# A head's normalised output: split from its PSUM bank into f16 halves and transposed by DMA, with the output projection three steps behind the scores

## The chip, the core and the metric

The kernel runs on one core of a Trainium2 chip. The metric is the device time of one execution in microseconds (us).

## The reference

```python
xn = layernorm(x)                                  # x is (8, 256, 256)
q, k, v = split(xn @ Wqkv_w.T + Wqkv_b)            # 8 heads of two 128-wide maps; 4 groups of k and v, each for 2 heads
p = softmax(causal(q0 @ k0.T * scale)) - lam * softmax(causal(q1 @ k1.T * scale))
o = p @ v                                          # (8, 256, 8 heads, 256)
o = o * rsqrt(mean(o * o) + EPS) * subln_w * (1 - LAMBDA_INIT)
s = o.reshape(8, 256, 2048) @ out_w.T + out_b
g = silu(moe(xn))                                  # top 2 of 8 experts, FFN 704
return x + s * g
```

## The kernel before

Every product is made in f16 pairs: a value is split into a high half and a low half, and three matmuls (high by high, low by high, high by low; lines 661 to 663) stand for one. The program has a start (layernorm, routing, weight splits), a stage of attention, and a stage of 39 expert tiles that follows it, with a short end.

The attention stage is a loop of 64 heads, 8 batches (b) of 8 heads (j), with n = 8b + j. Each engine runs its own program `step(b, j)` in a fixed, handwritten order, and semaphores tie them together. Step n computes the scores of head n (`score` on PE, `maxima` and `negate` on DVE, `exponentials` on ACT, `combine` on DVE), transposes and applies the probabilities of head n-1 (`transpose_p`, `p_hi`, `p_lo`, `weigh_values`, `squares`, `mean_square`, and `root` on POOL), and finishes head n-2: `out_coef` makes the coefficient rc, ACT's `normalise` writes the 256 columns of each of two query blocks from the PSUM bank bPV to `on` in f32, PE transposes the four 128x128 blocks into the bank bOT (`transpose_o`, line 801), ACT and DVE split bOT into `oth` and `otl` (`o_hi`, line 1023; `o_lo`, line 1353), and `project_out` adds the head to the bank bOUT. The bank bPV is single: `weigh_values` of the next head waits for s_onorm.

Between these, PE projects q, k and v for the heads two steps ahead (`proj`, two parts a step), and ACT and DVE split the result (`project_hi`, `project_lo`; v's part comes at odd j as line 1215). POOL's step is `root` (line 603, the result is read by rc), then one quarter of an expert's weights (`split`, lines 580, 581, 583), then at odd j the low half of v (`value_lo`, line 562). Once per batch DVE's `rows_out` (line 1420) moves bOUT to `so`, at the end of a step, and SP stores it.

SP's queue is in order too. In the attention stage it loads expert weights and x, and stores `so`; behind them stand the load of wd 4 (line 436), the loads of the first four expert tiles' rows (`load`, line 453), the last `store_s` and wd 5. PE's `xt(0, 0)` (line 739) transposes the first tile's rows in step 65; DVE's `wd_lo` (line 1316) splits the down weights, two of them after the last step, each after ACT's `wd_hi` (line 977).

In the profile, WK, GU and W are large SBUF tensors of which nearly all tiles here are views.

Of the kernel before, what the change touches and what calls it, by code (L numbers as in the profile page):

```python
# [7 lines left out]
F16 = mybir.dt.float16  # L8
# [42 lines left out]
def build(nc, x, wqkv, qkb, vb, lam_in, sub, wo, outb, gw, wgu, wd, fbias, out):  # L51
# [5 lines left out]
    with ExitStack() as ctx:  # L57
# [58 lines left out]
        on = view(1024).rearrange("p (b q n) -> p b q n", b=2, q=2)  # L116
        oth = view(512, F16).rearrange("p (b n) -> p b n", b=2)
        otl = view(512, F16).rearrange("p (b n) -> p b n", b=2)
# [116 lines left out]
        bPT, bPV, bOT, bOUT = (PS[:, i, :] for i in (4, 5, 6, 7))  # L235
# [69 lines left out]
        s_oT = sem("s_oT")  # L305
        s_oThi = sem("s_oThi")
        s_oTlo = sem("s_oTlo")
# [53 lines left out]

# [20 lines left out]
        def _(eng):  # L382
# [18 lines left out]
            def load_gu(e, k, before):  # L401

                if pos(before):
                    eng.wait_ge(s_gu_split, before)
                src = wgu[ds(e, 1), :, k, :].rearrange("a p n -> (a p) n")
                eng.dma_start(stage[:, k, 0:GUW], src).then_inc(s_gu_in[k], 16)

            def store_s(b):

                eng.wait_ge(s_so_ready, b + 1)  # L410
                eng.dma_start(s_dram[ds(b * S, S), :].rearrange("(q p) d -> p q d", p=P),
                              so.rearrange("p (q d) -> p q d", q=2)).then_inc(s_s_out, 16)

            eng.wait_ge(s_wohi, 4)
# [17 lines left out]
            load_gu(0, 0, 8 * (B - 2) + 4)  # L432
            load_gu(0, 1, 8 * (B - 2) + 8)

            def load_wd(e):
                eng.dma_start(WDRAW[e], wd[e]).then_inc(s_wd_in[e], 16)

            eng.wait_ge(s_gu_split, 8 * NE - 4)
            load_wd(0)
            eng.wait_ge(s_proj, 2 * NN)  # L440
            load_wd(1)
            load_wd(2)
            load_wd(3)
            eng.wait_ge(s_gu_split, 8 * NE)
            load_wd(4)

# [219 lines left out]
        def _(eng):  # L666
# [62 lines left out]
            def xt(t, j):  # L729
# [5 lines left out]
                if isinstance(t, int) and t * 4 + j == 0:  # L735
                    eng.wait_ge(s_oThi, NN)
                    eng.wait_ge(s_oTlo, NN)
# [36 lines left out]
            def weigh_values(b, j):  # L774
# [15 lines left out]
            def transpose_o(b, j):  # L790

                n, par = b * NH + j, j % 2
                if not has(n, 2):
                    return
                eng.wait_ge(s_onorm, n - 1)
                if pos(n - 2):
                    eng.wait_ge(s_oThi, n - 2)
                    eng.wait_ge(s_oTlo, n - 2)
                for q in range(2):
                    for eb in range(2):  # L800
                        l = nc.tensor.transpose(bOT[:, (q * 2 + eb) * P:(q * 2 + eb + 1) * P], on[:, par, q, eb * P:eb * P + P], ident32[:, :])  # L801
                l.then_inc(s_oT, 1)

            def project_out(b, j):
# [10 lines left out]
                for q in range(2):  # L815
                    for eb in range(2):
                        c = (q * 2 + eb) * P
                        l = three(bOUT[:, q * D:q * D + D], oth[:, par, c:c + P], otl[:, par, c:c + P],
# [4 lines left out]
            def step(b, j):  # L823
# [3 lines left out]
                transpose_o(b, j)  # L827
# [92 lines left out]
        def _(eng):  # L920
# [94 lines left out]
            def o_hi(b, j):  # L1015

                n, par = b * NH + j, j % 2
                if not has(n, 2):
# [32 lines left out]
            def normalise(b, j, lag):  # L1051
# [5 lines left out]
                if pos(n - lag - 1):  # L1057
                    eng.wait_ge(s_oT, n - lag - 1)
                for q in range(2):
                    l = act(on[:, par, q, :], bPV[:, q * VD:q * VD + VD], ACT.Copy, scale=rc[:, par, q:q + 1])  # L1060
                l.then_inc(s_onorm, 1)

            def step(b, j):
# [3 lines left out]
                o_hi(b, j)  # L1067
# [52 lines left out]
        def _(eng):  # L1120
# [225 lines left out]
            def o_lo(b, j):  # L1346
# [210 lines left out]
```

## Time and profile before

| | us |
|---|---|
| median of 3 runs | 861.63 |
| lowest and highest | 861.57, 863.67 |
| the profiled execution | 863.13 |
| its span in the profile | 861.4 |

The profile covers the span; the profiled execution's own time is 1.7 us more, and 1.5 us above the median of the runs. Busy shares of the span are PE 86%, DVE 70%, ACT 54%, POOL 42%. Step n = 8b + j is a step in which j has n's parity, so "even" and "odd" steps below are steps of even and odd j.

### The profile page before, as it was taken

The numbers are of one execution on the slowest core, as the hardware profiler recorded it, in microseconds if no ns is written. First come the engines' busy times: TensorE is split into PE (matmuls) and PEld (weight loads), VectorE is DVE, ScalarE is ACT, GpSimd is POOL, SyncE is SP. The second block draws the span as 40 slices with busy tenths as digits, with TensorE's granted clock in tenths as the row PEclk, the third lists the DMA queues.
The fourth block names the chain that finished last, engine by engine and source line by source line (L and its number), as shares of the span: only waits on it lengthen the run. The fifth ranks groups of instructions, "written<-read, shape, count | busy, mean of one in ns | idle before, by whom it ended". The sixth has DMA issues, their size and how long they took to land. (4 is left out here: it accounts for less than half of the span.)

```text
span 861.4 us, 20044 instructions
## 1 busy us (share of the span) xinstructions
PE 736.9 (86%) x6338; PEld 591.1 (69%) x6339; DVE 600.7 (70%) x1381; ACT 467.8 (54%) x1376; POOL 365.0 (42%) x420
## 2 busy tenths in 40 slices
PE   0637898999999999999999998579999999999930
PEld 0525687888888888888888887446666667666620
DVE  6897778888888888888888888565344444434426
ACT  2824676777787777777777777452222222222211
POOL 3765776444444545444444577711111111111115
PEclk9987999999999999999999999879999999999985
DMA  9511231101110100111011111542111111111165
GB/s 316 209 35 44 75 126 58 36 13 46 46 33 12 46 33 16 42 46 34 12 46 46 35 48 34 209 165 93 41 44 39 37 43 43 37 38 46 33 216 193
DMA packets 25447, 59.46 MB, mean 69 GB/s; under 512 B 3585, under 2 KB 12929, under 8 KB 25153
## 3 DMA queue, kind: packets, MB, share of 16 engines
q1 hardware_dynamic: 20656, 47.63, 16.2%
q0 software_dynamic: 3744, 10.27, 3.3%
q10 hardware_dynamic: 1008, 1.07, 0.5%
q8 instruction: 22, 0.36, 0.2%
q14 instruction: 17, 0.13, 0.1%
HBM read 42.66 MB, written 16.29 MB: 68 GB/s over the span
## 5 line engine op out<-in xcount | busy, mean ns | idle before, releaser
L661 PE MATMUL PS<-W,WK 128*128 128x256 f16 (+1 forms) x618 | 169.9, 275 | 2.7 <-DVE WK L1471 2.1
L662 PE MATMUL PS<-W,WK 128*128 128x256 f16 (+1 forms) x618 | 169.7, 275 | 0.0
L663 PE MATMUL PS<-W,WK 128*128 128x256 f16 (+1 forms) x618 | 169.6, 274 | 0.0
L645 POOL DMA_INDIRECT y_dram<-WK x39 | 37.5, 961 | 229.8 <-DVE WK L1492 225.8
L661 PE MATMUL PS<-WK 128*128 128x256 f16 (+1 forms) x448 | 116.8, 261 | 16.9 <-ACT WK L1011 13.2
L603 POOL TENSOR_TENSOR rm<-ms,half_c 128x2 f32<-128x2 f32 x64 | 45.4, 709 | 191.5 <-DVE ms L1398 191.3
L663 PE MATMUL PS<-WK 128*128 128x256 f16 (+1 forms) x448 | 117.0, 261 | 0.0
L662 PE MATMUL PS<-WK 128*128 128x256 f16 (+1 forms) x448 | 116.9, 261 | 0.0
L1011 ACT ACTIVATE WK<-PS,ngm 128x128 f32<-128x128 f32 (+1 forms) x256 | 105.3, 442 | 20.2 <-DVE ngm L1343 20.2
L661 PE MATMUL PS<-WK,W 128*128 128x256 f16 x384 | 107.3, 280 | 3.7 <-issue 2.7
L662 PE MATMUL PS<-WK,W 128*128 128x256 f16 x384 | 107.5, 280 | 0.0
L663 PE MATMUL PS<-WK,W 128*128 128x256 f16 x384 | 107.5, 280 | 0.0
L1099 ACT ACTIVATE WK<-PS 128x768 f16<-128x768 f32 x39 | 31.6, 810 | 130.8 <-PE PS L877 130.8
L1471 DVE TENSOR_TENSOR WK<-PS,WK 128x768 f16<-128x768 f32 x39 | 37.3, 957 | 90.1 <-ACT WK L1099 90.1
L1060 ACT ACTIVATE WK<-PS,rc 128x256 f32<-128x256 f32 x128 | 53.6, 470 | 71.0 <-DVE rc L1411 71.0
L661 PE MATMUL PS<-GU,WK 128*128 x234 | 85.6, 366 | 6.9 <-issue 3.8
L1223 DVE SCALAR_TENSOR_TENSOR WK<-PS,qkb,WK 128x256 f16<-128x256 f32 x192 | 83.2, 474 | 3.7 <-ACT WK L997 2.8
L663 PE MATMUL PS<-GU,WK 128*128 x234 | 85.5, 366 | 0.0
L662 PE MATMUL PS<-GU,WK 128*128 x234 | 85.4, 365 | 0.0
L997 ACT ACTIVATE WK<-PS,qkb 128x256 f16<-128x256 f32 x192 | 81.8, 491 | 6.4 <-PE PS L663 6.4
L801 PE MATMUL PS<-ident,WK 128*128 128x128 f32 x256 | 42.6, 290 | 33.8 <-ACT WK L1060 33.4
L661 PEld LDWEIGHTS PS<-W,WK 128*128 128x128 f16 x618 | 61.1, 99 | 11.0 <-issue 3.7
(191 smaller groups left out, 1854.3 us busy)
## 6 DMA issues: line engine op xcount, KB each, us to landing
stage<-in_wgu SPq DMA_DIRECT2D x16, 704.0 KB, 4.0
WK<-xrow_dram SPq DMA_DIRECT2D x39, 129.0 KB, 2.1
GU<-in_wqkv SPq DMA_DIRECT2D x4, 1024.0 KB, 14.1
GU<-y_dram SPq DMA_DIRECT2D x8, 512.0 KB, 7.0
stage<-in_wd SPq DMA_DIRECT2D x4, 768.0 KB, 4.6
W<-in_wd SPq DMA_DIRECT2D x4, 768.0 KB, 6.7
GU<-in_x SPq DMA_DIRECT2D x4, 512.0 KB, 8.7
s_dram<-WK SPq DMA_DIRECT2D x8, 256.0 KB, 2.2
```

What stands on the lines that cost most here:

```text
L603: eng.tensor_tensor(rm[:, par, :], ms[:, par, :], half_c[:, 0:2], ALU.pow).then_inc(s_rms, 1)
L645: eng.indirect_dma_start(y_dram, bass.IndirectOffsetOnAxis(ap=xg[:, q, 256:257].bitcast(U32), axis=0), yy[:, q, :], None).then_inc(s_y_out ...
L661: nc.tensor.matmul(o, ah, bh, start=first, stop=False, **kw)
L662: nc.tensor.matmul(o, al_, bh, start=False, stop=False, **kw)
L663: return nc.tensor.matmul(o, ah, bl, start=False, stop=last, **kw)
L801: l = nc.tensor.transpose(bOT[:, (q * 2 + eb) * P:(q * 2 + eb + 1) * P], on[:, par, q, eb * P:eb * P + P], ident32[:, :])
L997: l = act(dst, bPJ[i][:, m * S:m * S + S], ACT.Identity, bias=qkb64[:, col:col + 1])
L1011: l = act(ee[:, par, m, c], bS[:, m, c], ACT.Exp, bias=ngm[:, par, q, m:m + 1], scale=SCALE, accum_out=rs[:, par, m, q:q + 1])
L1060: l = act(on[:, par, q, :], bPV[:, q * VD:q * VD + VD], ACT.Copy, scale=rc[:, par, q:q + 1])
L1099: act(hh[:, last, :], GUP[:, last, 0:768], ACT.Copy).then_inc(s_hhi, 1)
L1223: last = v.scalar_tensor_tensor(out=dst, in0=bPJ[i][:, m * S:m * S + S], scalar=qkb64[:, col:col + 1], in1=hi_, op0=ALU.add, op1=ALU.subtract)
L1471: v.tensor_tensor(hl[:, last, :], GUP[:, last, 0:768], hh[:, last, :], ALU.subtract).then_inc(s_hlo, 1)
```

## The change

ACT's `normalise` now writes the high half of the normalised output straight from bPV (`onh`, f16), and DVE's `o_lo` makes the low half from bPV, rc and `onh` (`onl`), in two instructions in place of one. SP then transposes each half by a DMA from SBUF to SBUF into `oth` and `otl`. PE's `transpose_o` and ACT's `o_hi` are gone, and so is the bank bOT. `weigh_values` waits for s_olo too. `o_lo` stands before `p_lo` and `negate` on DVE, where it stood behind them. `project_out` comes in step n+3, `rows_out` at j = 2, and the stage has one step more. SP runs the steps too, each with its two transposes, and its loads and stores are placed between them by step.

```diff
-        on = view(1024).rearrange("p (b q n) -> p b q n", b=2, q=2)
-        oth = view(512, F16).rearrange("p (b n) -> p b n", b=2)
-        otl = view(512, F16).rearrange("p (b n) -> p b n", b=2)
+        onh = view(512, F16).rearrange("p (b q n) -> p b q n", b=2, q=2)
+        onl = view(512, F16).rearrange("p (b q n) -> p b q n", b=2, q=2)
+        oth = view(512, F16).rearrange("p (b c t) -> p b c t", b=2, c=4)
+        otl = view(512, F16).rearrange("p (b c t) -> p b c t", b=2, c=4)
...
-            for j in range(NH + 2):
+            for j in range(NH + 3):
...
+        def pairs(b, j, lag):
+            return b * (NH // 2) + (j - lag) // 2 + 1
...
+            def transpose_o(b, j):
+                n, par = b * NH + j, j % 2
+                if not has(n, 2):
+                    return
+                if pos(n - 3):
+                    eng.wait_ge(s_heads_out, n - 3)
+                    eng.sem_inc(s_load_turn, 1)
+                eng.wait_ge(s_onorm, n - 1)
+                eng.sem_inc(s_transpose_turn, 1)
+                eng.dma_start_transpose(oth[:, par, :, :], onh[:, par, :, :].rearrange("p q n -> p (q n)")).then_inc(s_oT_in[par], 16)
+                eng.wait_ge(s_olo, n - 1)
+                eng.sem_inc(s_transpose_turn, 1)
+                eng.dma_start_transpose(otl[:, par, :, :], onl[:, par, :, :].rearrange("p q n -> p (q n)")).then_inc(s_oT_in[par], 16)
+            def load_wd(e):
+                eng.dma_start(WDRAW[e], wd[e]).then_inc(s_wd_in[e], 16)
+            def beside(b, j):
+                first, last = isinstance(b, int) and b == 0, isinstance(b, int) and b == B - 1
+                if j == 4 and not first:
+                    store_s(b - 1)
+                if not last:
+                    if j == 4 and not first:
+                        load_gu(b + 1, 0, b * 8 - 4)
+                    if j == 5:
+                        eng.wait_ge(s_proj, b * 16 + 16)
+                        eng.sem_inc(s_load_turn, 1)
+                        load_xT(b + 1)
+                    if j == 7 and not first:
+                        load_gu(b + 1, 1, b * 8)
+                    return
+                if j == 3:
+                    load_gu(0, 0, 8 * (B - 2) + 4)
+                if j == 5:
+                    load_gu(0, 1, 8 * (B - 2) + 8)
+                if j == 7:
+                    eng.wait_ge(s_gu_split, 8 * NE - 4)
+                    load_wd(0)
+                    eng.wait_ge(s_proj, 2 * NN)
+                    load_wd(1)
+                    load_wd(2)
+                    load_wd(3)
+            def step(b, j):
+                transpose_o(b, j)
+                beside(b, j)
 
             eng.wait_ge(s_wohi, 4)
             eng.wait_ge(s_wolo, 4)
             load_gu(1, 0, 0)
+            load_gu(1, 1, 0)
             eng.wait_ge(s_xT_out, 16 * (B - 1))
-
-            def batch(b):
-                eng.wait_ge(s_proj, b * 16)
-                load_xT(b)
-                load_gu(b, 1, b * 8 - 8)
-                store_s(b - 1)
-                if not isinstance(b, int) or b + 1 < B:
-                    load_gu(b + 1, 0, b * 8 - 4)
-
-            batch(1)
-            with eng.Fori(2, B - 1) as b:
-                batch(b)
-            batch(B - 1)
-
...
+            steps(eng, step)
             eng.wait_ge(s_gu_split, 8 * NE)
             load_wd(4)
...
                 if pos(n - 1):
                     eng.wait_ge(s_onorm, n - 1)
+                    eng.wait_ge(s_olo, n - 1)
...
-            def transpose_o(b, j):
...
             def project_out(b, j):
 
-                n, par, hd = b * NH + j, j % 2, (j + NH - 2) % NH
-                if not has(n, 2):
-                    return
-                eng.wait_ge(s_oThi, n - 1)
-                eng.wait_ge(s_oTlo, n - 1)
-                if isinstance(n, int) and n == 2:
+                n, par, hd = b * NH + j, (j + 1) % 2, (j + NH - 3) % NH
+                if not has(n, 3):
+                    return
+                eng.wait_ge(s_oT_in[par], 32 * pairs(b, j, 3))
+                if isinstance(n, int) and n == 3:
                     eng.wait_ge(s_wolo, 4)
                 if hd == 0 and pos(b):
                     eng.wait_ge(s_so_ready, b)
...
                 l.then_inc(s_heads_out, 1)
...
                 transpose_p(b, j)
                 proj(b, j, 0)
-                transpose_o(b, j)
                 proj(b, j, 1)
...
-            def o_hi(b, j):
-
-                n, par = b * NH + j, j % 2
-                if not has(n, 2):
-                    return
-                eng.wait_ge(s_oT, n - 1)
-                if pos(n - 3):
-                    eng.wait_ge(s_heads_out, n - 3)
-                act(oth[:, par, :], bOT, ACT.Copy).then_inc(s_oThi, 1)
...
-                    eng.wait_ge(s_oT, n - lag - 1)
+                    eng.wait_ge(s_oT_in[par], 32 * pairs(b, j, lag + 2))
                 for q in range(2):
-                    l = act(on[:, par, q, :], bPV[:, q * VD:q * VD + VD], ACT.Copy, scale=rc[:, par, q:q + 1])
+                    l = act(onh[:, par, q, :], bPV[:, q * VD:q * VD + VD], ACT.Copy, scale=rc[:, par, q:q + 1])
                 l.then_inc(s_onorm, 1)
...
-                eng.wait_ge(s_oThi, n - 1)
+                eng.wait_ge(s_onorm, n - 1)
                 if pos(n - 3):
-                    eng.wait_ge(s_heads_out, n - 3)
-                v.tensor_tensor(otl[:, par, :], bOT, oth[:, par, :], ALU.subtract).then_inc(s_oTlo, 1)
+                    eng.wait_ge(s_oT_in[par], 32 * pairs(b, j, 4))
+                for q in range(2):
+                    last = v.scalar_tensor_tensor(out=onl[:, par, q, :], in0=bPV[:, q * VD:q * VD + VD], scalar=rc[:, par, q:q + 1],
+                                                  in1=onh[:, par, q, :], op0=ALU.mult, op1=ALU.subtract)
+                last.then_inc(s_olo, 1)
...
-                if j % NH != 1 or (isinstance(b, int) and b * NH + j < NH):
+                if j % NH != 2 or (isinstance(b, int) and b * NH + j < NH):
...
                 out_coef(b, j, 2)
                 maxima(b, j)
+                o_lo(b, j)
                 p_lo(b, j)
                 negate(b, j)
-                o_lo(b, j)
                 project_lo(b, j, 0)
                 combine(b, j)
```

**DVE, inside the loop over batches.** Before, from the end of step j = 1 to the first part of step j = 2. The ISA and REGISTER_ALU rows are semaphore work.

```order
L1215 TENSOR_TENSOR WK<-PS,vb_s 128x512
L1419 REGISTER_ALU
L1420 SCALAR_TENSOR_TENSOR WK<-PS,ob_s 128x512
L1411 TENSOR_TENSOR rc<-rm,am 128x2
L1329 REGISTER_ALU
L1334 TENSOR_REDUCE mx<-PS 128x2 x2
L1362 TENSOR_TENSOR WK<-PS,WK 128x384
L1343 SCALAR_TENSOR_TENSOR ngm<-mx,lc 128x4
L1353 TENSOR_TENSOR WK<-PS,WK 128x512
L1218 ISA
L1223 SCALAR_TENSOR_TENSOR WK<-PS,qkb,WK 128x256 x2
```

Of the changed kernel, from the end of step j = 2 to the first part of step j = 3:

```order
L1226 SCALAR_TENSOR_TENSOR WK<-PS,qkb,WK 128x256 x2
L1425 REGISTER_ALU
L1426 SCALAR_TENSOR_TENSOR WK<-PS,ob_s 128x512
L1417 TENSOR_TENSOR rc<-rm,am 128x2
L1332 REGISTER_ALU
L1337 TENSOR_REDUCE mx<-PS 128x2 x2
L1357 SCALAR_TENSOR_TENSOR WK<-PS,rc,WK 128x256 x2
L1368 TENSOR_TENSOR WK<-PS,WK 128x384
L1346 SCALAR_TENSOR_TENSOR ngm<-mx,lc 128x4
```

`rows_out` (1420, now 1426) has moved from behind v's part (1215) in an odd step to behind a q part (now 1226) in an even one, and `o_lo` (1353, now 1357) from behind ngm to between the maxima and `p_lo`.

**SP, the end of the attention stage.** Before:

```order
L406 DMA stage<-in_wgu 128x1408 [waits s_gu_split] x2
L436 DMA stage<-in_wd 128x1536 [waits s_gu_split]
L436 DMA W<-in_wd 128x1536 [waits s_proj]
L436 DMA W<-in_wd 128x1536 x2
L436 DMA stage<-in_wd 128x1536 [waits s_gu_split]
L453 DMA WK<-xrow_dram 128x258 [waits s_scores,s_scat_out]
L453 DMA WK<-xrow_dram 128x258 x3
L411 DMA s_dram<-WK 128x2x256 [waits s_so_ready]
```

Of the changed kernel, from the loads of step 63 on:

```order
L438 DMA stage<-in_wd 128x1536 [waits s_gu_split]
L438 DMA W<-in_wd 128x1536 [waits s_proj]
L438 DMA W<-in_wd 128x1536 x2
L432 DMA_TRANSPOSE WK<-WK 128x4x128 [waits s_heads_out,s_onorm]
L435 DMA_TRANSPOSE WK<-WK 128x4x128 [waits s_olo]
L432 DMA_TRANSPOSE WK<-WK 128x4x128 [waits s_heads_out,s_onorm]
L435 DMA_TRANSPOSE WK<-WK 128x4x128 [waits s_olo]
L438 DMA stage<-in_wd 128x1536 [waits s_gu_split]
L485 DMA WK<-xrow_dram 128x258 [waits s_scores,s_scat_out]
L485 DMA WK<-xrow_dram 128x258 x3
L419 DMA s_dram<-WK 128x2x256 [waits s_so_ready]
```

The load of wd 4 and the rows of the first expert tiles now stand behind the four transposes of the last two heads.

## Rows read from the trace of the kernel before

**Rows 1.** Timeline of PE in an odd step: start, us, engine, line, tiles, idle before

```profile
349.23 0.27 PE L663 MATMUL PS<-WK,W 128*128 128x256 f16 x1
350.07 0.66 PE L801 MATMUL PS<-ident,WK 128*128 128x128 f32 x4 [0.57 <-ACT WK L1060]
350.56 0.27 PE L661 MATMUL PS<-W,WK 128*128 128x256 f16 x1
```

**Rows 2.** Timeline of DVE, an even and an odd step

```profile
343.22 1.12 DVE L1343 SCALAR_TENSOR_TENSOR ngm<-mx,lc 128x4 f32<-128x4 f32 x1
...
346.13 0.18 DVE L1372 RECIPROCAL ri<-rs 128x4 f32<-128x4 f32 x1 [0.40 <-ACT WK L1011]
...
347.77 0.88 DVE L1223 SCALAR_TENSOR_TENSOR WK<-PS,qkb,WK 128x256 f16<-128x256 f32 x2
348.56 0.58 DVE L1411 TENSOR_TENSOR rc<-rm,am 128x2 f32<-128x2 f32 x1
349.06 1.01 DVE L1334 TENSOR_REDUCE mx<-PS 128x2 f32<-128x256 f32 x2
350.43 0.56 DVE L1362 TENSOR_TENSOR WK<-PS,WK 128x384 f16<-128x384 f32 x1 [0.35 <-ACT WK L1033]
350.90 0.15 DVE L1343 SCALAR_TENSOR_TENSOR ngm<-mx,lc 128x4 f32<-128x4 f32 x1
351.64 0.69 DVE L1353 TENSOR_TENSOR WK<-PS,WK 128x512 f16<-128x512 f32 x1 [0.59 <-ACT WK L1023]
...
353.25 0.18 DVE L1372 RECIPROCAL ri<-rs 128x4 f32<-128x4 f32 x1
...
360.94 0.18 DVE L1372 RECIPROCAL ri<-rs 128x4 f32<-128x4 f32 x1 [0.40 <-ACT WK L1011]
```

**Rows 3.** Timeline of ACT in the same odd step

```profile
350.99 0.63 ACT L1023 ACTIVATE WK<-PS 128x512 f16<-128x512 f32 x1
351.46 0.41 ACT L1011 ACTIVATE WK<-PS,ngm 128x128 f32<-128x128 f32 x1
```

**Rows 4.** Timeline of POOL over the same two steps

```profile
343.17 1.16 POOL L562 TENSOR_TENSOR WK<-WK 128x512 f16<-128x512 f32 x1
...
348.35 0.78 POOL L580 TENSOR_TENSOR GU<-stage,es_c 128x352 f32 x1
349.08 0.78 POOL L581 TENSOR_TENSOR stage<-stage,es_c 128x352 f32<-128x352 f32 x1
```

**Rows 5.** Page: a small transfer's time to landing, and a queue of small packets

```profile
WK<-xrow_dram SPq DMA_DIRECT2D x39, 129.0 KB, 2.1
...
q10 hardware_dynamic: 1008, 1.07, 0.5%
```

**Rows 6.** Timeline of SP: the issue of the first tiles' rows

```profile
553.82 1.80 SPq L453 DMA_DIRECT2D WK<-xrow_dram  x4
```

**Rows 7.** DMA issues, 550 to 580 us: KB each, median us to landing

```profile
WK<-xrow_dram SPq DMA_DIRECT2D x4, 129.0 KB, 4.3
```

**Rows 8.** Timeline of ACT and PE, steps 65 and after

```profile
558.25 0.84 ACT L1060 ACTIVATE WK<-PS,rc 128x256 f32<-128x256 f32 x2 [3.80 <-DVE rc L1411]
...
561.76 0.58 PE L739 MATMUL PS<-ident,WK 128*128 128x128 f16 x4 [1.50 <-DVE WK L1353]
562.14 0.42 PE L661 MATMUL PS<-W,WK 128*128 128x256 f16 x1
...
564.70 0.63 PE L661 MATMUL PS<-GU,WK 128*128 x1
```

**Rows 9.** Timeline of DVE after the last step

```profile
565.61 0.68 DVE L1420 SCALAR_TENSOR_TENSOR WK<-PS,ob_s 128x512 f32<-128x512 f32 x1
567.30 1.76 DVE L1316 SCALAR_TENSOR_TENSOR W<-W 128x1536 f16<-128x1536 f32 x1 [1.01 <-ACT W L977]
```

**Rows 10.** Timeline of PE and ACT in step 3, in the first batch

```profile
101.75 0.66 PE L801 MATMUL PS<-ident,WK 128*128 128x128 f32 x4 [3.03 <-ACT WK L1060]
...
106.19 0.47 ACT L1047 ACTIVATE WK<-PS,al 128x256 f32<-128x256 f32 x1 [1.29 <-issue]
```

More of the change, by code:

```diff
@@ L234, in build @@
         GUP = PS[:, 0:6, :].rearrange("p (a b) n -> p a (b n)", a=2)
-        bPT, bPV, bOT, bOUT = (PS[:, i, :] for i in (4, 5, 6, 7))
+        bPT, bPV, bOUT = (PS[:, i, :] for i in (4, 5, 7))
         s_x_in = [sem(f"s_x_in{i}") for i in range(XG)]
@@ L304, in build @@
         s_onorm = sem("s_onorm")
-        s_oT = sem("s_oT")
-        s_oThi = sem("s_oThi")
-        s_oTlo = sem("s_oTlo")
+        s_olo = sem("s_olo")
+        s_oT_in = [sem(f"s_oT_in{i}") for i in range(2)]
+        s_load_turn = sem("s_load_turn")
+        s_transpose_turn = sem("s_transpose_turn")
         s_heads_out = sem("s_heads_out")
@@ L410, in store_s @@
                 eng.wait_ge(s_so_ready, b + 1)
+                eng.sem_inc(s_load_turn, 1)
                 eng.dma_start(s_dram[ds(b * S, S), :].rearrange("(q p) d -> p q d", p=P),
                               so.rearrange("p (q d) -> p q d", q=2)).then_inc(s_s_out, 16)
+            def transpose_o(b, j):
[4 more added lines that the diff above has]
+                    eng.wait_ge(s_heads_out, n - 3)
+                    eng.sem_inc(s_load_turn, 1)
+                eng.wait_ge(s_onorm, n - 1)
[15 more added lines that the diff above has]
+                        eng.wait_ge(s_proj, b * 16 + 16)
+                        eng.sem_inc(s_load_turn, 1)
+                        load_xT(b + 1)
[16 more added lines that the diff above has]
+                beside(b, j)
             eng.wait_ge(s_wohi, 4)
@@ L416, in _ @@
             load_gu(1, 0, 0)
+            load_gu(1, 1, 0)
             eng.wait_ge(s_xT_out, 16 * (B - 1))
-            def batch(b):
-                eng.wait_ge(s_proj, b * 16)
-                load_xT(b)
-                load_gu(b, 1, b * 8 - 8)
-                store_s(b - 1)
-                if not isinstance(b, int) or b + 1 < B:
-                    load_gu(b + 1, 0, b * 8 - 4)
-            batch(1)
-            with eng.Fori(2, B - 1) as b:
-                batch(b)
-            batch(B - 1)
[L432 to L443, printed above, removed]
+            steps(eng, step)
             eng.wait_ge(s_gu_split, 8 * NE)
@@ L734, in xt @@
                     eng.wait_ge(s_xgT_ready, t * 4 + j)
-                if isinstance(t, int) and t * 4 + j == 0:
-                    eng.wait_ge(s_oThi, NN)
-                    eng.wait_ge(s_oTlo, NN)
                 for q in range(4):
@@ L788, in weigh_values, with project_out @@
                 l.then_inc(s_pv, 1)
-            def transpose_o(b, j):
-                n, par = b * NH + j, j % 2
-                if not has(n, 2):
+            def project_out(b, j):
+                n, par, hd = b * NH + j, (j + 1) % 2, (j + NH - 3) % NH
+                if not has(n, 3):
                     return
[L795 to L804, printed above, removed]
-                n, par, hd = b * NH + j, j % 2, (j + NH - 2) % NH
-                if not has(n, 2):
-                    return
-                eng.wait_ge(s_oThi, n - 1)
-                eng.wait_ge(s_oTlo, n - 1)
-                if isinstance(n, int) and n == 2:
+                eng.wait_ge(s_oT_in[par], 32 * pairs(b, j, 3))
+                if isinstance(n, int) and n == 3:
                     eng.wait_ge(s_wolo, 4)
@@ L816, in project_out @@
                     for eb in range(2):
-                        c = (q * 2 + eb) * P
-                        l = three(bOUT[:, q * D:q * D + D], oth[:, par, c:c + P], otl[:, par, c:c + P],
+                        c = q * 2 + eb
+                        l = three(bOUT[:, q * D:q * D + D], oth[:, par, c, :], otl[:, par, c, :],
                                   woh[:, 2 * hd + eb, :], wol[:, 2 * hd + eb, :],
@@ L1013, in exponentials @@
                 l.then_inc(s_exped, 1)
-            def o_hi(b, j):
-                n, par = b * NH + j, j % 2
-                if not has(n, 2):
-                    return
-                eng.wait_ge(s_oT, n - 1)
-                if pos(n - 3):
-                    eng.wait_ge(s_heads_out, n - 3)
-                act(oth[:, par, :], bOT, ACT.Copy).then_inc(s_oThi, 1)
             def p_hi(b, j):
@@ L1066, in step @@
                 project_hi(b, j, 0)
-                o_hi(b, j)
                 exponentials(b, j)
```

## The prediction

> **What bounds the kernel now.** The page gives PE 86% of the span, more than any other engine, so the first question is whether PE sets the pace of the attention stage, where nearly all of the change lies. I read one pair of steps there on each engine's timeline, since v's part and POOL's `value_lo` come in every second step. DVE's reciprocal marks the pace: from 346.13 to 353.25 to 360.94, so the odd step takes 7.12 us and the even one 7.69 [rows 2], 14.81 the pair.
>
> PE waits in that pair: in the odd step it sits idle 0.57 us in front of `transpose_o`, released by ACT's `normalise` [rows 1]. An engine that waits for others in a steady loop isn't its bound. The loop that closes runs over DVE, ACT and POOL: rc, maxima, ngm (DVE), the exponentials (ACT), reciprocal, probabilities and mean square (DVE), `root` (POOL), rc again.
>
> In the even step the last thing to end in that loop is on POOL. ngm is a tiny instruction, 0.15 us in the odd step, but it takes 1.12 us from 343.22 in the even one and ends at 344.34 [rows 2]; POOL's `value_lo` (line 562) runs from 343.17 to 344.33 [rows 4]. So ngm, whose inputs all lie in SBUF, was held until POOL's instruction had ended. rc shows the same: it starts at 348.56 and ends at 349.14 [rows 2], just as POOL's line 580 ends, 348.35 plus 0.78 [rows 4]. The Trainium skill has a rule for this, in "SBUF — State Buffer", on the port pair that DVE and GpSimd share: a DVE instruction with two SBUF inputs and a GpSimd instruction that reads SBUF exclude each other, whoever starts first, and a DVE instruction with one SBUF input is free. Both rows agree with it. By that rule `rows_out` and the new `o_lo`, which read PSUM, go free, and an rc that comes second is held in full, which is the +5.0 below rather than the +1.2.
>
> In the odd step POOL is free when ngm comes (350.90), and ACT's own queue is last: `o_hi` from 350.99, the exponentials at 351.46 [rows 3].
>
> **The change part by part.**
>
> *PE.* The four transposes hold PE from 350.07 to 350.56, 0.49 us a step, and 0.57 of waiting in front of them goes in the odd step [rows 1]. Both fall in an engine that waits for the loop already, so I count nothing. PE's wait moves in front of `weigh_values`, which now needs `o_lo`.
>
> *Even step.* `o_lo` becomes two instructions like line 1223's pair, 0.79 us from its start to the next start (347.77 to 348.56) [rows 2]. In the odd step of before, maxima end at 350.07 (349.06 plus 1.01), p_lo starts at 350.43 after 0.35 of waiting for ACT, and ngm 0.47 later at 350.90 [rows 2]. With `o_lo` between, `p_lo` starts at 350.07 + 0.79 = 350.86 and ngm at 351.33: 0.43 later. In the even step the same 0.43 puts ngm at 343.65, still ahead of the end of POOL's 344.33. Cost nothing; cover left 0.68 us, and whatever exceeds it would count once for each of some 30 even steps.
>
> *Odd step.* ACT is ready for the exponentials at 350.99 instead of 351.46, since `o_hi` is gone [rows 3]. But ngm now ends at 351.33 + 0.15 = 351.48, and 0.05 for the handover gives 351.53. The 0.47 us that ACT gains are eaten by the order on DVE; the step is 0 to 0.07 us longer. DVE's 0.59 us wait for `o_hi` [rows 2] becomes a wait for the exponentials, in front of the reciprocal. For 28 such steps (32 without the first batch's four, where POOL's scatters fill the step) that is 0 to +2.0 us; I take +1.0.
>
> *rows_out.* It moves from an odd step's end to an even one's, once in each of batches 1 to 7. There it follows line 1223's pair: it starts at 348.56 and rc behind it at 348.56 + 0.60 = 349.16 (its row lasts 0.68 [rows 9], less the 0.09 by which the pair overlaps its successor). rc alone had come at 348.56, in time to be served when line 580 ended at 349.13. At 349.16 POOL's next, line 581, has been running since 349.08 and ends at 349.86 [rows 4]. If rc is held for it, it ends at 349.86 instead of 349.14: +0.72 us, seven times, +5.0. If it slips through, it costs 0.17 seven times, +1.2. The margin is only 0.08 us, but the ngm row, which came 0.05 us behind its POOL instruction and was held to the end, speaks for the full price. I take +5.0. Nothing behind rc gives it back, since the loop is closed.
>
> *The transposes.* No DMA transpose is in the trace. A half is 128 KB. The nearest row is the 129 KB load that lands in 2.1 us, below; above, the same load behind other traffic, 4.3 us [rows 5, 7]; a queue of small packets took 0.07 us a packet and engine (0.5% of 16 times 861.4 us over 1008) [rows 5], so a transfer cut into hundreds of pieces for each DMA engine would take more than either. The low half can be issued when `o_lo` ends, at 350.07 + 0.88 = 350.95, and PE wants it behind `weigh_values` of the next step, at least a step's 7.4 us later. I take 2 to 4 us each, hidden. On SP's queue nothing of before is late in the loop: the loads' conditions are fulfilled when their steps come, and SP waited for them before as well.
>
> *The end of the stage.* Here SP's order costs. The first tile's rows were issued at 553.82 [rows 6]; now they stand behind the low transpose of head 63, which needs `normalise` and `o_lo` of that head. In step 64 `o_lo` delays `p_lo`, and with it `squares` and rc, by some 0.35, so `normalise` runs from 558.60 instead of 558.25 and ends at 559.44 [rows 8]. `o_lo` adds 0.88: 560.32. Two issues on SP (the transpose, wd 4) at 0.45 each (1.80 for four [rows 6]): 561.22. Landing 4.3 us later [rows 7], because wd 4 is again ahead of it: 565.5. PE's `xt(0, 0)` was at 561.76 [rows 8]. Its 0.38 (561.76 to 562.14), and then not one but two heads' projections, since the last is three steps behind, at 2.56 each (562.14 to 564.70) [rows 8]: 571.0. DVE's `rows_out` (0.68) stands in front of `wd_lo(2)`, which then starts at 571.7 instead of 567.30 [rows 9]: +4.4 us. From `wd_lo(2)` on, DVE and ACT take turns until the second expert tile can start, so I pass all of it on. At twice PE's pace there, the projections would cost 2.6 us less in all, giving +1.8; and slower transposes ahead of the loads add their excess.
>
> *The first batch.* In step 3 PE waits 3.03 us for `normalise` with a projection queued behind it, and ACT's `squares` later waits 1.29 us [rows 10]. That projection no longer waits. Gain 0 to 1.3 us, I take 1.0.
>
> **The sum**: +1.0 +5.0 +4.4 -1.0 = +9.4 on the profiled execution's own 863.13, so 872.5; the median of the runs stood 1.5 lower, so **871.0** against 861.63.
>
> **The rivals.** 0.3% or 2.6 us is about what a measurement of this kernel can tell from no change.
>
> *Faster: PE was the pace after all.* For it: 86% busy, and the transposes are its own work. Against it: the 0.57 us wait. If it were true, 0.49 a step and 0.57 an odd step come back, 62 x 0.49 + 31 x 0.57 = 48 us: 814. If only DVE's 0.59 us in the odd step comes back (ngm earlier than I place it), 18 us less, 852 with the other terms. Together 0.09. It decides as soon as `o_lo` leaves ngm ahead of ACT's 350.99.
>
> *rc slips through POOL's pair*: 867.2. It decides within 0.08 us. 0.15.
>
> *The transposes bound the step.* Two of them pass one queue in each step, so above 3.7 us each they take over from the 7.4 us loop. At the 4.3 us of the loaded row it is 8.6 a step, +1.2 x 62 = 74 us: 945. For it: nothing in the trace prices a transpose. Against it: the plain 129 KB at 2.1. 0.10. The Trainium skill, "VectorE: DVE Perf Modes", on the three transpose paths, gives 1309 ns for a 128x128 block by DMA against 390 for TensorE and advises TensorE where PSUM will do. If the four blocks of a half went one after another at that price, a step would have 10.5 us of transposes, an estimate from that page, and the kernel would be near 1060; no row here shows it.
>
> *The DVE-ACT loop suffers more than 0.07.* More than 0.68 us late at ngm in even steps, PE's wait before `weigh_values` reaching `squares`, or PE's clock falling as its waits grow longer than 0.57. 0.1 to 0.3 us a step: 877 to 890. 0.12.
>
> *Nothing shows*: rc slips through and the end's delay is absorbed: 861 to 864. 0.06.
>
> **How the numbers follow.** The main case, 867 to 876, has 0.48. The range 861 to 884 leaves out the faster case, the slow transposes and the worst of the loop's. Faster: 0.09. Within 0.3%: 0.06 and some of the neighbours, 0.10. Slower: 0.81.
>
> **What would show it.** No line 801 and no line 1023; PE idle in front of `weigh_values`, released by DVE; the reciprocal's pair still at 14.8 us; ngm in the even step still ending with POOL's `value_lo`; ngm to exponentials without a gap in the odd step; behind each batch's `rows_out` an rc held until POOL's line 581 ends; transposes landing in 2 to 4 us; `xt(0, 0)` near 566 plus the stage's shift, and the expert stage as long as before. Wrong it would be if the pair got shorter, or if PE waited for a DMA in every step.

## The result, and the profile after

| | us, median | lowest to highest | runs |
|---|---|---|---|
| before | 861.60 | 861.08 to 863.67 | 4 |
| changed | 873.37 | 872.22 to 874.16 | 4 |

The ratio is 1.0131, 95% interval 1.011 to 1.0152: 11.8 us slower, 9.4 forecast. The profiled execution took 874.16 us (span 872.4) against 863.13 (span 861.4), 11.0 more.

**The steady steps are as long as before.** From the timeline of DVE in the changed kernel (as [rows 2]): an even step and the odd one behind it.

```profile
344.10 0.72 DVE L1417 TENSOR_TENSOR rc<-rm,am 128x2 f32<-128x2 f32 x1
344.75 1.01 DVE L1337 TENSOR_REDUCE mx<-PS 128x2 f32<-128x256 f32 x2
345.90 0.88 DVE L1357 SCALAR_TENSOR_TENSOR WK<-PS,rc,WK 128x256 f16<-128x256 f32 x2
346.70 0.55 DVE L1368 TENSOR_TENSOR WK<-PS,WK 128x384 f16<-128x384 f32 x1
347.16 0.54 DVE L1346 SCALAR_TENSOR_TENSOR ngm<-mx,lc 128x4 f32<-128x4 f32 x1
...
349.48 0.18 DVE L1378 RECIPROCAL ri<-rs 128x4 f32<-128x4 f32 x1 [1.00 <-ACT WK L1025]
...
354.66 0.15 DVE L1346 SCALAR_TENSOR_TENSOR ngm<-mx,lc 128x4 f32<-128x4 f32 x1
...
356.60 0.18 DVE L1378 RECIPROCAL ri<-rs 128x4 f32<-128x4 f32 x1 [1.00 <-ACT WK L1025]
```

The odd step is still 7.12 us from reciprocal to reciprocal, and a pair 14.80. What changed is where DVE waits: 1.00 us in front of each reciprocal. In the even step ngm starts later and takes only 0.54 us, but it ends where it ended before, with POOL's `value_lo`, as POOL's timeline shows beside [rows 4] (346.53 plus 1.15 is 347.68):

```profile
344.03 0.78 POOL L612 TENSOR_TENSOR GU<-stage,es_c 128x352 f32 x1
...
346.53 1.15 POOL L594 TENSOR_TENSOR WK<-WK 128x512 f16<-128x512 f32 x1
```

In the odd step ACT now waits for ngm, where [rows 3] had `o_hi` in front of the exponentials:

```profile
354.85 0.37 ACT L1025 ACTIVATE WK<-PS,ngm 128x128 f32<-128x128 f32 x1 [0.37 <-DVE ngm L1346]
```

**Once a batch rc is held.** DVE, behind `rows_out`, in batch 3 and in batch 7:

```profile
276.45 0.68 DVE L1426 SCALAR_TENSOR_TENSOR WK<-PS,ob_s 128x512 f32<-128x512 f32 x1
277.05 0.72 DVE L1417 TENSOR_TENSOR rc<-rm,am 128x2 f32<-128x2 f32 x1
...
516.22 0.68 DVE L1426 SCALAR_TENSOR_TENSOR WK<-PS,ob_s 128x512 f32<-128x512 f32 x1
516.82 0.15 DVE L1417 TENSOR_TENSOR rc<-rm,am 128x2 f32<-128x2 f32 x1
```

POOL's second multiplication of the split in the same places:

```profile
276.98 0.78 POOL L613 TENSOR_TENSOR stage<-stage,es_c 128x352 f32<-128x352 f32 x1
...
516.86 0.78 POOL L613 TENSOR_TENSOR stage<-stage,es_c 128x352 f32<-128x352 f32 x1
```

rc that starts 0.07 us behind POOL's instruction ends with it (277.77 and 277.76). In batch 7 rc starts 0.04 us ahead of it and takes 0.15. The prediction had this margin at 0.08 us; it fell to the dear side six times and to the cheap side once. Against the trace of before, the end of rc moves by 0.72 to 0.74 us in each of the six steps, and by 0.04 in the seventh, which has the same `rows_out` in front of rc: once `rows_out` has pushed rc behind POOL's instruction, it is the hold by POOL that sets the price.

**The end.** Timeline of SP, then of PE, then of DVE, from head 63's output on (as [rows 6, 8, 9]):

```profile
564.27 1.19 SPq L432 DMA_TRANSPOSE WK<-WK  x1
565.57 1.20 SPq L435 DMA_TRANSPOSE WK<-WK  x1
566.83 0.57 SPq L438 DMA_DIRECT2D stage<-in_wd  x1
567.50 1.80 SPq L485 DMA_DIRECT2D WK<-xrow_dram  x4
```

```profile
572.00 0.61 PE L768 MATMUL PS<-ident,WK 128*128 128x128 f16 x4 [11.60 <-DMA WK<-xrow_dram]
572.40 0.42 PE L693 MATMUL PS<-W,WK 128*128 128x256 f16 x1
...
577.13 0.38 PE L693 MATMUL PS<-GU,WK 128*128 x1
```

```profile
577.34 0.69 DVE L1426 SCALAR_TENSOR_TENSOR WK<-PS,ob_s 128x512 f32<-128x512 f32 x1 [2.60 <-PE PS L695]
577.94 1.75 DVE L1319 SCALAR_TENSOR_TENSOR W<-W 128x1536 f16<-128x1536 f32 x1
```

`wd_lo(2)` starts at 577.94 instead of 567.30. These 10.64 us are nearly the whole difference of 11.0. Followed from step to step against the trace of before, rc starts later by these parts: -0.36 us already at step 2, +1.14 in the first batch (steps 2 to 9), +3.91 from step 9 to step 63, +0.40 at the last rc, and 5.56 from there to `wd_lo(2)`.

**The transposes.** In the table of windows (stretch, then busy time of PE, PE's loads, DVE, ACT and POOL, clock, DMA share, GB/s), two transposes issued at 360.67 and 361.97:

```profile
361.80:362.40 0.60, 0.33 (x4) 0.26 (x4) 0.60 (x2) 0.00 (x0) 0.60 (x1) 1.00 0.90 185
...
363.00:363.60 0.60, 0.60 (x8) 0.53 (x7) 0.29 (x1) 0.60 (x4) 0.00 (x0) 1.00 0.71 144
363.60:364.20 0.60, 0.60 (x8) 0.54 (x6) 0.00 (x0) 0.60 (x5) 0.00 (x0) 1.00 0.37 74
```

One keeps all 16 DMA engines for some 0.6 us (0.90 of one stretch of 0.60, with a rest behind it).

### The profile page after: what moved, and what is told of

Same layout as the page of the kernel before. It is cut to its first block and busy times, and to the rows that moved or that the text cites. A ratio compares the mean times of both kernels' runs of the same rounds, so it can differ in the third digit from the quotient of the medians.

```text
span 872.4 us, 19781 instructions
## 1 busy us (share of the span) xinstructions
PE 708.2 (81%) x6082; PEld 563.3 (65%) x6083; DVE 596.1 (68%) x1445; ACT 439.8 (50%) x1312; POOL 364.5 (42%) x420
## 2 busy tenths in 40 slices
DMA packets 95078, 76.24 MB, mean 87 GB/s; under 512 B 73216, under 2 KB 82560, under 8 KB 94784
## 3 DMA queue, kind: packets, MB, share of 16 engines
q1 hardware_dynamic: 90288, 64.42, 26.5%
## 5 line engine op out<-in xcount | busy, mean ns | idle before, releaser
L693 PE MATMUL PS<-W,WK 128*128 128x256 f16 (+1 forms) x618 | 171.9, 278 | 2.7 <-DVE WK L1477 2.1
L694 PE MATMUL PS<-W,WK 128*128 128x256 f16 (+1 forms) x618 | 171.7, 278 | 0.0
L695 PE MATMUL PS<-W,WK 128*128 128x256 f16 (+1 forms) x618 | 171.6, 278 | 0.0
L693 PEld LDWEIGHTS PS<-WK 128*128 128x128 f16 x448 | 44.4, 99 | 98.6 <-issue 95.0
L1064 ACT ACTIVATE WK<-PS,rc 128x256 f16<-128x256 f32 x128 | 53.6, 470 | 77.9 <-DVE rc L1417 77.9
```

The costliest lines, as they stand in the source:

```text
L693: nc.tensor.matmul(o, ah, bh, start=first, stop=False, **kw)
L694: nc.tensor.matmul(o, al_, bh, start=False, stop=False, **kw)
L695: return nc.tensor.matmul(o, ah, bl, start=False, stop=last, **kw)
L1064: l = act(onh[:, par, q, :], bPV[:, q * VD:q * VD + VD], ACT.Copy, scale=rc[:, par, q:q + 1])
```

## The experiments

A ratio is to the kernel before, in runs on the same chip, with its 95% interval; the changed kernel stands at 1.0131. "The shift" is the start of rc less its start in the trace of before, in the same step, read from DVE's timelines. "The circle" is the loop over DVE, ACT and POOL that the prediction describes. Experiments 1 and 2 are the two mends that later ones combine.

**1. The rows' addition away from POOL's pair.**

```diff
-                if j % NH != 2 or (...):
+                if j not in (3, NH + 2) or (...):
@@ step of DVE
                 project_lo(b, j, 0)
+                if j == 3:
+                    rows_out(b, j)
                 combine(b, j)
...
-                rows_out(b, j)
+                if j > 3:
+                    rows_out(b, j)
```

> This is the changed kernel with rows_out taken from the end of step j = 2 to step j = 3, between project_lo(0) and combine, where DVE waits 1.00 us for the exponentials. Theory A: the 0.73 us that the trace shows at each of the six rc behind a rows_out is POOL's line 613 holding that rc, so it goes with the move: 6 x 0.73 = 4.4 us less, near 869. Rival B: the growth once per batch is the 0.68 us of DVE work, or the load and store that SP does in steps 3 and 4, and stays: 873.

867.88 us, ratio 1.0054 (1.0033 to 1.0074), near the 869 of theory A. `rows_out` now fills a part of DVE's wait for the exponentials, which falls from 1.00 to 0.40 us in front of this reciprocal, and the reciprocals stay 7.12 apart:

```profile
270.54 0.18 DVE L1378 RECIPROCAL ri<-rs 128x4 f32<-128x4 f32 x1 [1.00 <-ACT WK L1025]
...
276.58 0.68 DVE L1426 SCALAR_TENSOR_TENSOR WK<-PS,ob_s 128x512 f32<-128x512 f32 x1
277.66 0.18 DVE L1378 RECIPROCAL ri<-rs 128x4 f32<-128x4 f32 x1 [0.40 <-ACT WK L1025]
```

The edit takes `rows_out` away from rc, and with it both its own work and POOL's hold. So it shows that the place in front of rc is the cause; the part of the hold is read from the seven rc above.

**2. The last stage's loads ahead of head 63's transposes.** In SP's program, `load_wd(4)` and the four loads of the first tiles' rows go from behind the steps into `beside` of step 64.

> This is the changed kernel with the load of wd 4 and the four loads of the first tiles' rows issued in step 64, ahead of the transposes of head 63. Theory A: PE waits 11.6 us for these rows because SP's queue holds them until 567.50; issued near 558 to 559 they land by 564, xt(0, 0) comes some 8 us earlier, and then the projection of head 63 sets the end, so wd_lo(2) is about 5 us earlier: 868. Rival B: the end is set by head 63's transposes and POOL's wd_pool, which ends at 569.2, and moves by less than 2 us: 872.

867.61 us, ratio 1.0059 (1.0039 to 1.008), as theory A had it (868). SP, PE and DVE at the end:

```profile
557.35 2.23 SPq L445 DMA_DIRECT2D WK<-xrow_dram  x4
```

```profile
564.91 0.61 PE L769 MATMUL PS<-ident,WK 128*128 128x128 f16 x4 [5.58 <-DMA WK<-xrow_dram]
```

```profile
571.03 1.76 DVE L1320 SCALAR_TENSOR_TENSOR W<-W 128x1536 f16<-128x1536 f32 x1 [0.34 <-ACT W L992]
```

`wd_lo(2)` is 3.73 us later than in before, and so is the last rc (3.73): nothing of the 5.56 at the end is left, although two heads are still projected there.

**3. Both.**

> Both mends together: the addition of a batch's rows on VectorE moved into step 3 behind the first low half, and the loads of the last stage handed to SyncE's queue ahead of head 63's transposes. If the batches and the end are two separate sums (theory), the gains add: each alone took away about 6 us of the 11.8, so the ratio comes to 0.995 to 1.002, about 861 to 864, with no growth of the shift per batch and the last stage's rows landing before they are wanted. If both act on one and the same wait at the end (rival), the second gives nothing more: ratio 1.004 to 1.006, 866 to 868.

862.28 us, ratio 1.0006 (0.9988 to 1.0024), within the 861 to 864 of the theory: the two sums are separate, and together with the first batch's scatter they are all of the slowdown that the measurement can tell.

| shift of rc, us | step 2 | 9 | 63 | last (65) |
|---|---|---|---|---|
| changed kernel | -0.36 | 0.78 | 4.69 | 5.08 |
| 1. rows moved | -0.48 | -1.37 | -1.49 | -1.08 |
| 2. loads early | -0.86 | -0.38 | 3.54 | 3.73 |
| 3. both | -1.22 | -2.06 | -2.13 | -1.72 |

From step 9 to 63 it grows by 3.91 and 3.92 with `rows_out` where the change put it, and by -0.12 and -0.07 where it was moved: so `rows_out` in front of rc is this growth. From step 2 to 9 the four programs are alike, yet the shift goes by +1.14, -0.89, +0.48 and -0.84. The expected part is in all four: from step 4 to step 5 the shift falls by 0.85 to 0.87 us. In the changed kernel ACT's `squares` now waits 0.44 us there instead of the 1.29 of [rows 10]:

```profile
105.97 0.47 ACT L1051 ACTIVATE WK<-PS,al 128x256 f32<-128x256 f32 x1 [0.44 <-issue]
```

The rest are events that some of these traces have and others not; there is one trace of each kernel. In the changed kernel's trace step 4 grows by 1.01, with this DVE instruction taking 1.90 us beside two POOL instructions that ran one behind the other until 98.97, where experiments 1 to 3 show it at 0.44:

```profile
97.37 1.90 DVE L1291 TENSOR_TENSOR GU<-tf,GU 128x273 f32<-128x273 f32 x1
```

Step 6 then adds 0.89 (1.23 in experiment 2, nothing in 1 and 3), with the maxima waiting 1.37 us for the scores at 110.07. I did not find out what decides it.

**4. The output's low half behind the negation.** Order on DVE: `p_lo`, `negate`, `o_lo`.

> This is the changed kernel with o_lo on DVE behind p_lo and negate, as in the kernel before. Theory A (the loop over DVE, ACT and POOL sets the step): in odd steps ngm is ready 0.8 us earlier and the exponentials start when ACT is free, some 0.4 us earlier; in even steps ngm stays held by POOL's value_lo. 28 x 0.4 = 11 us less: 862. Rival B (PE's weigh_values is now as late as the loop allows): o_lo comes later for it, squares and mean_square wait, and the gain is lost: 873 or more.

870.71 us, ratio 1.0098 (1.0063 to 1.0133).

The trace has the wait where this edit put it. Three rows of the table of waits over 230 to 470 us (line waited for: us in total, times, longest):

```profile
PE PS L693 <- DVE WK L1357: 25.4, 33, 1.2
...
ACT WK L1051 <- issue: 12.1, 32, 0.4
...
DVE ri L1378 <- ACT WK L1025: 7.9, 32, 0.3
```

DVE's wait before the reciprocal fell from 1.0 to 0.3 us, but PE now waits for `o_lo` before it weighs the values, and the squares, the mean square and rc come later. The gain was in the first batch; in each later one the shift grew by some 0.5 us, and by more in the last. It is mostly the rival's result (862 against 873 or more were expected), and the interval overlaps that of the changed kernel (1.011 to 1.0152), so the 3 us between the medians are not clear of noise.

**5. A third of the output projection.** Of the three products (high by high, low by high, high by low) only the first is computed, so the output lacks the two correction products.

> This is the changed kernel with only one of the three matmuls in each product of project_out (the low halves are left out of the output projection), 0.87 us less PE work in each step. Theory A: PE waits for the loop, so the attention steps keep 14.81 us a pair; only the two projections after the last step get shorter, at half clock 1.7 us each: 3.4 less, 870. Rival B: PE still sets the pace in part (PE 81% busy): up to 64 x 0.87 = 56 us less, 817.

870.80 us, ratio 1.0091 (1.0064 to 1.0117). The shift grows by 3.96 us from step 9 to step 63, and by 3.91 without the edit: 8 fewer matmuls a step moved no step. PE doesn't bound the changed kernel, as theory A had it (870). The rest lies in the first batch's scatter and at the end, where the two heads' projection is a third as long.

**6 and 7. GpSimd's order**, in the changed kernel and in the kernel before.

```diff
                 root(b, j, 1)
-                split(b, j)
                 value_lo(b, j)
+                split(b, j)
```

> GpSimd takes the low half of the values ahead of the split of the expert weights in odd steps. Theory: the loop's pace is set by the circle of VectorE, ScalarE and GpSimd, and in it by GpSimd's order: in every second step VectorE's one small operation between the low half of the probabilities and the exponentials waits 0.4 us behind GpSimd's subtraction, and VectorE waits 1.0 us before each reciprocal. Then each pair of steps gets 0.3 to 0.7 us shorter, 32 pairs: 8 to 20 us, ratio to the kernel before 0.99 to 1.005, 854 to 866, and TensorE's busy share rises from 81%. Rival: TensorE with its weight loads and the exponentials sets the pace, GpSimd's order then moves only waits: within 2 us of the changed kernel, ratio 1.011 to 1.016; or the value halves come late behind their high half and GpSimd stands still for them, which makes it slower.

> The same order of GpSimd in the kernel before, which has its transposes on TensorE. If the circle of VectorE, ScalarE and GpSimd sets the pace of both kernels (theory), it gains as much as the changed kernel does by it, within 2 us: ratio 0.98 to 0.99. If TensorE in the kernel before stands close behind that circle (rival), it gains clearly less here, by 3 us or more, since its steps carry four more transposes and an eviction that the changed kernel has not; then the change would pay once the circle is shortened.

The changed kernel: 865.48 us, ratio 1.0041 (1.0028 to 1.0055). The kernel before: 845.13, ratio 0.9797 (0.9769 to 0.9825). The first lies in its theory's 854 to 866, at the slow end. So the circle sets both kernels' pace, and POOL's order is a part of it; but the kernel before gains 17 us by it and the changed one 8. That both gain alike failed, and so did its rival, which had the kernel before gain less: it was the changed kernel that had something close behind. Both kernels over 230 to 470 us in the table of windows, the one before first:

```profile
230.00:470.00 240.00, 239.46 (x2323) 213.95 (x2322) 197.73 (x570) 191.83 (x663) 122.27 (x154) 1.00 0.10 33
```

```profile
230.00:470.00 240.00, 216.25 (x2090) 188.72 (x2090) 198.65 (x580) 170.36 (x607) 116.00 (x146) 1.00 0.29 70
```

With POOL's new order the kernel before runs at TensorE's pace, busy for 239.46 of 240 us; without this edit the same view has 230.00, and 212.78 for the changed kernel. With it the changed kernel still has TensorE idle for 24, and DVE still waits 1.00 us in front of each reciprocal:

```profile
DVE ri L1378 <- ACT WK L1025: 33.0, 33, 1.0
```

**8. GpSimd's order with both mends.**

> GpSimd's order and both mends together. Theory: the three gains add, as they come from the steps, the batches and the end: ratio 0.97 to 0.99, 838 to 854. Rival: once the steps are shorter the rows' addition is hidden or uncovered elsewhere and the sum falls short: not below the kernel before with GpSimd's order alone, that is no version with the transposes by DMA pays.

858.25 us, ratio 0.9959 (0.9938 to 0.9979): outside the 838 to 854 expected, and 13 us above the kernel before with the same order, as the rival had it. The circle is still too long. Its pair is 14.49 us (7.37 and 7.12), that of the kernel before with the same order 14.07 (7.13 and 6.94).

**9 and 10. GpSimd's order, and `o_lo` behind the negation**, alone and with both mends.

> GpSimd takes the values' low half first, and VectorE forms the output's low half behind the probabilities' low half and the maxima's negation. In the kernel before, GpSimd's order brought 17 us and TensorE then stood busy for 239.5 of 240 us, 7.1 us a step; in the changed kernel the same order brought 8, with 1.0 us of waiting before each reciprocal, since the exponentials start behind the output's low half. Theory: that position is what holds the changed kernel once GpSimd doesn't; with it moved back the steps go to between 6.6 us (TensorE's own work in a step of the changed kernel) and 7.1, so the time falls at least 8 us below that with GpSimd's order alone: 835 to 857, ratio 0.97 to 0.995. Rival: the wait only moves to the output's low half and the weighing of the values behind it, as it did when this one edit stood alone: 860 to 866.

> The same with the rows' addition in step 3 and the last stage's loads ahead of the last transposes. Theory: 5 to 12 us less than without these two: 826 to 850, and below the kernel before with GpSimd's order (845), so that transposes by DMA pay once TensorE is the pace. Rival: the circle through VectorE still sets the pace, then it comes to 850 to 858, and TensorE's transposes cost nothing in either kernel that DMA could save.

Both times lie in the theories' ranges: 846.88 us, ratio 0.982 (0.9785 to 0.9855), and 841.45 us, ratio 0.9742 (0.9722 to 0.9761). The edit that brought 3 us alone (4), not clear of noise, brings 19 once POOL takes the values first. The windows and waits of 10:

```profile
230.00:470.00 240.00, 228.15 (x2202) 199.44 (x2202) 203.22 (x606) 182.43 (x640) 124.81 (x157) 1.00 0.29 70
```

```profile
DVE ri L1379 <- ACT WK L1026: 12.6, 30, 0.7
...
PE PS L694 <- DVE WK L1358: 9.3, 26, 0.6
...
DVE mx L1338 <- PE PS L788: 4.2, 14, 0.5
```

A step is 6.96 us on average over this stretch, 7.04 in the kernel before with GpSimd's order. TensorE isn't full (228 of 240 us), so a circle sets the pace here still, where 10's theory had TensorE alone. TensorE now waits for `o_lo` in most steps (26 of 34) and DVE's maxima wait for TensorE's scores in some (14), so the circle now runs over TensorE too. This is the fastest of all the versions. It lies 0.55% under the kernel before with GpSimd's order alone, by ratios from two sets of runs whose intervals only just stay apart (0.9761 and 0.9769); the two were not timed side by side.

**11 and 12. The projection two steps behind**, in the changed kernel, and in version 10 with `rows_out` at j = 1.

```diff
-                n, par, hd = b * NH + j, (j + 1) % 2, (j + NH - 3) % NH
-                if not has(n, 3):
+                n, par, hd = b * NH + j, j % 2, (j + NH - 2) % NH
+                if not has(n, 2):
                     return
-                eng.wait_ge(s_oT_in[par], 32 * pairs(b, j, 3))
+                eng.wait_ge(s_oT_in[par], 32 * pairs(b, j, 2))
```

> The changed kernel with the output projection two steps behind the scores again, the rows' addition at j = 1 and one step less; the transposes stay on DMA. In the trace of the changed kernel the low half of a head is issued at 354.78, the data of such a transfer had ended some 1.8 us after the issue began, and TensorE comes to the projection at 355.8: it waits 0.8 to 1.0 us for the DMA in each step, which its idle time (1.3 us between the end of a head's scores and the maxima) covers. Theory: the steps keep their 14.8 us the pair, the seven rows' additions cost nothing (-4.0), the end has one projection less (-2.4): 865 to 869, ratio 1.003 to 1.008. Rival: a transpose takes clearly longer than 1.8 us until its semaphore, the scores come late and each step grows by 0.3 us or more: above 880.

> The fast version (GpSimd's order, the output's low half behind the negation, the last loads early) with the projection two steps behind and the rows' addition at j = 1. There TensorE has only 12 us of 240 idle and the low half is made 0.9 us later. Theory: the wait for the DMA, 1.5 to 2 us a step, isn't covered and the step grows by 0.5 us or more: above 860, so that the third step behind pays where TensorE is close to the pace. Rival: the wait is absorbed, 838 to 845.

898.23 us, ratio 1.0408 (1.0383 to 1.0432), and 942.46, ratio 1.0915 (1.0889 to 1.0941). The first expectation failed; the second held (above 860). The first was right for most steps: the pairs are 14.82 (7.69 and 7.13), with this wait of PE's for the low half that SP had issued at 354.41:

```profile
356.90 0.28 PE L693 MATMUL PS<-W,WK 128*128 128x256 f16 x1 [0.95 <-DMA WK<-WK]
...
396.07 0.28 PE L693 MATMUL PS<-W,WK 128*128 128x256 f16 x1 [2.91 <-DMA WK<-WK]
```

From the start of the issue to PE's start it is 2.49 us, and the table of DMA issues over 230 to 470 us has the same median to landing:

```profile
WK<-WK SPq DMA_TRANSPOSE x61, 2.5
```

That is longer than the 1.8 of the theory, as its rival said, and yet these steps didn't grow. The time lies above 880, where the rival had it, by another path that I hadn't seen: one long step at the start of each batch from 2 on, 9.3 to 12.2 us, here the one from 393.57 to 404.58. These six make some 19 us beyond ordinary steps, and the first batch is some 5 us longer. SP's timeline in front of it, with the two issues that PE's second row waited for:

```profile
390.88 0.34 SPq L413 DMA_DIRECT2D stage<-in_wgu  x1
391.91 1.21 SPq L432 DMA_TRANSPOSE WK<-WK  x1
393.23 1.19 SPq L435 DMA_TRANSPOSE WK<-WK  x1
```

The load of the expert weights waits in SP's queue for POOL's split, which ended at 390.64, and the transposes wait behind the load: issued some 2 us late, and moved beside the load's 704 KB. The changed kernel has the same thing and hides it by its third step:

```profile
376.41 0.34 SPq L413 DMA_DIRECT2D stage<-in_wgu  x1
377.43 1.20 SPq L432 DMA_TRANSPOSE WK<-WK  x1
```

In version 12 nearly every step waits (PE for the transposes 43.7 us of 240, its weight loads 50.6, the two largely at the same time). So the third step behind the scores is what makes the transposes free; with two they cost 24 us here and more where the loop is shorter.

## Why the prediction was right, and where it was off

It said 871.0 and slower; the median was 873.37, and the main path was the one that it described. Against the profiled executions it was 9.4 forecast and 11.0 measured:

| step of the sum | forecast | measured | from |
|---|---|---|---|
| odd step | +1.0 | 0 | reciprocals 7.12 apart before and after |
| even step | 0 | 0 | ngm ends with `value_lo` |
| `rows_out` in front of rc | +5.0 | +3.9 | growth from step 9 to 63; -0.1 where it is moved (1, 3) |
| `o_lo` in front of `p_lo`, step 64 | +0.35 | +0.40 | last rc |
| end of the stage beyond that | +4.05 | +5.56 | last rc to `wd_lo(2)`; 0 in experiment 2 |
| first batch | -1.0 | +1.14 | -0.87 as meant, +1.90 in two events |
| start of the span and rest | none | about 0 | -0.36, +0.39 |

The terms missed by -1.0 (odd step), -1.1 (`rows_out`), +1.5 (end) and +2.1 us (first batch). That the sum is off by only 1.6 is in part luck: they cancel.

**What bounds it.** Right: the circle of DVE, ACT and POOL, and not PE. A third of the projection moved nothing (5), POOL's order alone moved 17 us in the kernel before (7). The change took PE's transposes out of an engine that waited, and got nothing for it. In the kernel before, though, PE stood close behind: 7.04 us a step, against 7.41, is what it reached in 7.

**The odd step** had 0 to 0.07 us a step, of which the sum took the middle; 0 was right: ACT's wait of 0.37 us for ngm took the place of `o_hi`.

**rows_out** delayed rc as priced, by 0.72 to 0.74 us a batch, six times instead of seven. In the last batch rc came 0.04 us ahead of POOL's instruction. "Nothing behind rc gives it back" was nearly right: 0.5 us in all came back in the steps between, 0.2 of it in one step of batch 1. The rule quoted from the Trainium skill ("SBUF — State Buffer", the port pair of DVE and GpSimd) fits both cases: who starts first excludes the other.

**The end** was mis-sized by 1.5 us, and the term that missed is the issue of a transpose on SP. I took 0.45 us, from plain loads; it takes 1.20 (1.19 to 1.33 over all 128). High and low together, the first pushing the second, put the rows' loads at 567.50 where my sum, moved by the stage's own shift of 4.68 us, had 565.9. The landing took 4.5 us against 4.3, and the two projections were 0.4 us shorter (4.73 against 5.12). Their first matmuls take 0.42 us, behind 11.60 us in which PE stood idle, and their last 0.27, behind 4.7 us in which it was busy. The granted clock, third from the end of each row of the table of windows, rises between the two from 0.50 (1.2 GHz) to 1.00 (2.4 GHz):

```profile
575.00:576.00 1.00, 1.00 (x6) 0.72 (x5) 0.00 (x0) 1.00 (x1) 0.00 (x0) 0.50 0.00 0
...
577.00:578.00 1.00, 1.00 (x8) 0.51 (x7) 0.66 (x2) 0.00 (x0) 0.00 (x0) 1.00 0.00 0
```

**The first batch** held the gain that I described, in all four traces, and other events of up to 1.9 us on top of it. My range for this term, 0 to 1.3, was too narrow: it did not allow for holds by POOL there, although the term for the loop rested on just such holds.

**The transposes.** 2.5 us from issue to landing (11) lies in the 2 to 4 assumed, and the trace shows one transfer of four blocks with its data through all 16 engines in some 0.6 us. At the 1309 ns for a 128x128 block that the Trainium skill has in "VectorE: DVE Perf Modes", in the table of the three transpose paths, four blocks one after another would have been 5.2 us, an estimate. That rival is refuted. "On SP's queue nothing of before is late in the loop" was wrong in one place a batch, the load that waits for POOL's split, and the third step covered it.

## What to carry to other kernels

Removing work from an engine that waits can pay only after the circle that it waits for has been shortened: the same change cost 11.8 us on this kernel, nothing that could be measured with its two side effects mended, and was part of the fastest version once POOL's order and `o_lo`'s place were put right. Even there it was worth only some 0.5% over the kernel before with POOL's order alone, which is one moved line. Ask of each moved instruction what stands behind it in its queue, once a batch and at the end, and not only in the steady step. Two changes that bring little alone (here POOL's order with 8 us and `o_lo` behind the negation with 3, in the changed kernel) can be two holds on one circle; together they brought some 27 (9).

## What the runs showed of the hardware that I had not expected

- A transpose by DMA from SBUF to SBUF (128x512, f16) takes 1.20 us of SP's queue to issue, where a plain load takes 0.34 to 0.57. It landed 2.5 us after its issue began (median of 61, experiment 11).
- Its data take all 16 DMA engines for some 0.6 us. The page of the changed kernel has 95078 packets, against 25447 before, and 26.5% of the engines' time in their queue against 16.2%; no step of the changed kernel shows a wait for them.
- A DVE instruction with two inputs in SBUF that starts 0.04 us ahead of POOL's takes 0.15 us; 0.07 us behind it, 0.72. Held behind one POOL instruction with a second close behind, it came free only after both (1.90 us instead of 0.44, in the first batch).

```profile
q1 hardware_dynamic: 90288, 64.42, 26.5%
...
WK<-WK SPq DMA_TRANSPOSE x128
```
